# Edge tiles of 128 with the carries added to the end rows, and ScalarE's output steps taken one step later

## The diff under test

A tile takes 128 edges, so that there are 196 tiles in 49 units instead of 200 (199 of them used) in 50, and `B0`, `C0`, `D0` and `E0` come 1, 2, 2 and 2 ticks earlier. There are no spare rows now: the tiles' carries are added by VectorE to copies of the rows 0 and 127 of each tile, which are read from and written back to `h_of_src`. The zeroing of the gathers' buffers goes. In the output, ScalarE's square root, square and copy of the turned rows in step `f` are those of one unit earlier, and TensorE takes the first part of unit `f - 2` ahead of the transposes of unit `f`. Node units still come every second tick.

```diff
@@ -23,9 +23,8 @@
 NO_ROW = 1 << 20
 PAD = float(1 << 20)
 
-VE = 126
-TILES = 200
-TILES_USED = -(-E // VE)
+VE = P
+TILES = -(-E // VE)
 HALF = TILES // 2
 EH = 4
 W = EH * D
@@ -108,7 +107,7 @@
 def edge_rows_in(e):
 
     b = e % RI
-    return sum(16 * (EH - (TILES - TILES_USED) * (i % AU == AU - 1)) for i in range(b, e + 1, RI))
+    return sum(16 * EH for i in range(b, e + 1, RI))
 
 
 def back_rows(u):
@@ -211,8 +210,8 @@
         flags = sb("end_flags", [P, TILES, 2], F32, s_a)
         endc, mask = sb("tile_ends_col", [HALF, 2, 2], F32, s_a), sb("tile_masks", [HALF, 2, 2, TILES], F32, s_a)
         amat, bmat = (sb(n, [HALF, 2, TILES], F32, s_a) for n in ("from_before", "from_after"))
-        flT, flr, fixs = (sb("end_sums_T", [D, 2 * TILES], F32, s_a), sb("end_sums", [HALF, 4, D], F32, s_a),
-                          sb("tile_fixes", [HALF, 4, D], F32, s_a))
+        flT = sb("end_sums_T", [D, 2 * TILES], F32, s_a)
+        flr, fixs, endr = (sb(n, [HALF, 4, D], F32, s_a) for n in ("end_sums", "tile_fixes", "end_rows"))
         srow, gsel = ring("src_row", [P, EH * P], 3, s_a), ring("from_here", [P, EH * P], 2, s_a)
         brow, bparts, brest = (sb(n, [3, 4 * P], F32, s_a) for n in ("bias_rows", "bias_parts", "bias_rest"))
         bpart = sb("bias_part", [3, 4 * P], BF16, s_a)
@@ -286,6 +285,7 @@
         varred, rooted, scaled = sem("varred"), sem("rooted"), sem("scaled")
         normed_e, normed_d = sem("normed_e"), sem("normed_d")
         v_own, a_own = sem("vec_steps"), sem("act_steps")
+        endr_in = sem("endr_in")
         srow_in, drow_in = sems("srow_in", 3), sems("drow_in", 3)
         g_set, searched, counted, pos_set = sem("g_set"), sem("searched"), sem("counted"), sem("pos_set")
         ends_done, ends_out, ends_back, fixes, fixes_out, fixed = (
@@ -408,11 +408,16 @@
                 if g == 12:
                     sync.wait_ge(tail_set, 2)
                     sync.dma_start(by_slot(d_tab)[:, :, D:TW], tail[:, :, :]).then_inc(tail_kept, 16)
+                if g == B0 + 3:
+                    sync.wait_ge(normed_e, AU)
+                    for c in range(2):
+                        for k, row in enumerate((0, VE - 1)):
+                            sync.dma_start(endr[:, 2 * c + k, :], ag[row:row + 1, c * HALF:(c + 1) * HALF, :]).then_inc(endr_in, 16)
                 if g == B0 + 4:
                     sync.wait_ge(fixes_out, 1)
                     for c in range(2):
-                        for k in range(2):
-                            sync.dma_start(ag[VE + k:VE + k + 1, c * HALF:(c + 1) * HALF, :],
+                        for k, row in enumerate((0, VE - 1)):
+                            sync.dma_start(ag[row:row + 1, c * HALF:(c + 1) * HALF, :],
                                            fixs[:, 2 * c + k, :]).then_inc(fixed, 16)
                 m = DENSE_AT.get(g - 9)
                 if m is not None:
@@ -423,11 +428,11 @@
                 u = g - 8 - B0
                 if 0 <= u < AU:
                     sync.wait_ge(x1_e, u + 1)
-                    sync.dma_start(by_tile(d_x1, u), x1e[u % 4][0:VE, 0, :, :]).then_inc(x1_kept[u % 4], 16)
+                    sync.dma_start(by_tile(d_x1, u), x1e[u % 4][:, 0, :, :]).then_inc(x1_kept[u % 4], 16)
                 u = g - 11 - B0
                 if 0 <= u < AU:
                     sync.wait_ge(rows_e, u + 1)
-                    sync.dma_start(by_tile(d_tab, u)[:, :, 0:D], trow[u % 3][0:VE, :, :]).then_inc(t_kept[u % 3], 16)
+                    sync.dma_start(by_tile(d_tab, u)[:, :, 0:D], trow[u % 3][:, :, :]).then_inc(t_kept[u % 3], 16)
                 if g == C0 - 2:
                     for u in range(3):
                         load_ef(u)
@@ -487,11 +492,10 @@
                 index = isrc if e < AU else idst
                 for k in range(EH):
                     t = e % AU * EH + k
-                    if t < TILES_USED:
-                        pool.indirect_dma_start(
-                            out=xe[b][0:VE, 0, k, :], out_offset=None, in_=x,
-                            in_offset=bass.IndirectOffsetOnAxis(ap=index[0:VE, t:t + 1], axis=0),
-                            bounds_check=top, oob_is_err=False).then_inc(edge_in[e % RI], 16)
+                    pool.indirect_dma_start(
+                        out=xe[b][:, 0, k, :], out_offset=None, in_=x,
+                        in_offset=bass.IndirectOffsetOnAxis(ap=index[:, t:t + 1], axis=0),
+                        bounds_check=top, oob_is_err=False).then_inc(edge_in[e % RI], 16)
 
             pool.wait_ge(pos_set, 1)
             pool.wait_ge(tail_kept, 16)
@@ -594,10 +598,6 @@
                 if g == B0 + 3:
                     act.wait_ge(ends_done, AU)
                     act.activation(flT[:, :], pfl[0:D, 0:2 * TILES], ACT.Copy).then_inc(ends_out, 1)
-                if g == B0 + 4:
-                    act.wait_ge(fixes, 1)
-                    act.activation(fixs[:, :, :], pfl[0:HALF, 0:4 * D].rearrange("p (k f) -> p k f", f=D),
-                                   ACT.Copy).then_inc(fixes_out, 1)
 
                 if g - 1 in STAT_NO:
                     act.wait_ge(scaled, STAT_NO[g - 1] + 1)
@@ -718,29 +718,28 @@
                 f = F_STEP.get(g)
                 if f is None:
                     continue
-                u = f - 1
+                u = f - 2
                 if 0 <= u < CU:
                     act.wait_ge(clamped, u + 1)
                     act.activation(qf[u % 3][:, 1, :], qf[u % 3][:, 0, :], ACT.Sqrt).then_inc(rooted_f, 1)
+                u = f - 1
+                if 0 <= u < CU:
+                    act.wait_ge(chained, EH * (u + 1))
+                    wait(act, added, u - 2)
+                    act.activation(sqf[u % 3][:, :, :].rearrange("p c j -> p (c j)"),
+                                   gg[u % RB][:, :, :, :].rearrange("p c t f -> p (c t f)"), ACT.Square).then_inc(squared_f, 1)
+                    act.wait_ge(turned_f, u + 1)
+                    act.activation(hTf[u % 3][:, :], pTo[:, 0:W], ACT.Copy).then_inc(copied_f, 1)
+                    if u == 0:
+                        act.activation(hTx[:, :], pTo[:, 0:P], ACT.Copy).then_inc(hTx_set, 1)
                 u = f - 3
                 if 0 <= u < CU:
                     act.wait_ge(added, u + 1)
                     wait(act, row_put[u % 3], landed(u - NR, u % 3, 3, 16 * EH))
                     act.activation(flat(rowf[u % NR][:, :, :]), pso[u % 2][:, 0:W], ACT.Copy).then_inc(rows_set, 1)
-                u = f
-                if 0 <= u < CU:
-                    act.wait_ge(turned_f, u + 1)
-                    wait(act, added, u - 2)
-                    act.activation(hTf[u % 3][:, :], pTo[:, 0:W], ACT.Copy).then_inc(copied_f, 1)
-                    if u == 0:
-                        act.activation(hTx[:, :], pTo[:, 0:P], ACT.Copy).then_inc(hTx_set, 1)
-                if u == 41:
+                if f == 41:
                     act.wait_ge(base_mm, 1)
                     act.activation(xbase[:, :], pxo[:, 0:D], ACT.Copy).then_inc(base_set, 1)
-                if 0 <= u < CU:
-                    act.wait_ge(chained, EH * (u + 1))
-                    act.activation(sqf[u % 3][:, :, :].rearrange("p c j -> p (c j)"),
-                                   gg[u % RB][:, :, :, :].rearrange("p c t f -> p (c t f)"), ACT.Square).then_inc(squared_f, 1)
 
             act.wait_ge(x_steps, 1)
             act.activation(xs[:, :, :], gx[:, :, :].rearrange("p k (h j) -> p (k h) j", j=HD), ACT.Square).then_inc(x_act, 1)
@@ -936,6 +935,21 @@
                 f = F_STEP.get(g)
                 if f is None:
                     continue
+                if f == 40:
+                    ten.wait_ge(hTx_set, 1)
+                    ten.wait_ge(x1x_in, 16)
+                    ten.wait_ge(g_done, 2 * GROUPS)
+                    rows_out(pxo, hTx, Wv, 1, 1, None)
+                    ten.matmul(pxo[:, 0:P], ident[:, :], flat(x1x[:, :, :]), start=False, stop=True,
+                               skip_group_check=True).then_inc(base_mm, 1)
+                u = f - 2
+                if 0 <= u < CU:
+                    p = pso[u % 2]
+                    ten.wait_ge(back_in[u % RB], back_rows(u))
+                    ten.wait_ge(copied_f, u + 1)
+                    wait(ten, rows_set, u - 1)
+                    rows_out(p, hTf[u % 3], Wv, 1, EH // 2, None)
+                    ten.matmul(p[:, 0:W], ident[:, :], flat(xf[u % RB][:, :, :]), start=False, stop=False, skip_group_check=True)
                 u = f
                 if 0 <= u < CU:
                     ten.wait_ge(back_in[u % RB], back_rows(u))
@@ -945,21 +959,8 @@
                     for j in range(EH // 2):
                         ins = ten.transpose(pTo[:, j * P:(j + 1) * P], thf[u % RB][:, 2 * j:2 * j + 2, :], ident[:, :])
                     ins.then_inc(turned_f, 1)
-                if u == 40:
-                    ten.wait_ge(hTx_set, 1)
-                    ten.wait_ge(x1x_in, 16)
```

(50 more changed lines are left out.)

## The computation

```python
h = relu(layernorm(x))
agg = segment_sum(relu(h[src]), dst)                      # step 1
x = x + relu(relu((h + agg) @ W1 + b1) @ W2 + b2)
h = relu(layernorm(x))                                    # step 2, 8 heads of 8
Q, K, V = relu(h @ Wq + bq), h @ Wk + bk, h @ Wv + bv
norm = deg_inv[src] * deg_inv[dst] * edge_weight
hidden = V * hopwise[0]
for hop in range(3):
    if hop == 0:
        Kj = relu(K[src] + edge_attr)
        M = segment_sum(norm * outer(Kj, V[src]), dst)    # 8 x 8 x 8 per node
    else:
        M = segment_sum(norm * M[src], dst)
    H = einsum("nhi,nhij->nhj", Q, M)
    hidden += hopwise[hop + 1] * H / max(1, rms(H))       # rms over the 8 of a head
out = x + hidden
```

## Baseline

| what | value |
|---|---|
| time, median of 3 runs | 1853.97 us (1852.41 to 1856.8) |
| the profiled execution's own time | 1850.93 us |
| its span | 1849.1 us |
| PE busy | 1360.0 us (74%) |
| DVE (VectorE) busy | 1494.2 us (81%) |
| ACT (ScalarE) busy | 1022.3 us (55%) |
| POOL (GpSimd) busy | 1235.8 us (67%) |
| first gather of the outer products starts | 725.36 us |
| first scatter of the output starts | 1586.38 us |
| last scatter starts | 1839.16 us |

### Profiler output for the unedited kernel

One profiled execution on the slowest core, in us unless ns is written; L12 is line 12 of the kernel. 1 busy time (PEld: TensorE's weight loads), 2 busy tenths in 40 slices (PEclk: granted clock), 3 DMA queues, 4 the chain that ended last, 5 costly groups with the idle time before them and its releaser, 6 DMA issues. The chain is left out here.

```text
span 1849.1 us, 22280 instructions
## 1 busy us (share of the span) xinstructions
PE 1360.0 (74%) x5821; PEld 849.1 (46%) x5821; DVE 1494.2 (81%) x3234; ACT 1022.3 (55%) x2835; POOL 1235.8 (67%) x1191
## 2 busy tenths in 40 slices
PE   3657877778889895778877377777477888777773
PEld 3445666655556663445544133333233344455552
DVE  6857877879998984899999799999355667599994
ACT  4647787758888784454554355554355455423331
POOL 7777776716666622777771677775677756777776
PEclk9777899879997787887886688999899899988887
DMA  4294334235555553899997588887344434366660
GB/s 126 71 56 129 101 101 110 74 81 142 145 135 149 128 129 84 266 315 298 313 312 266 188 294 311 297 313 284 111 126 136 139 114 145 90 169 175 176 175 20
DMA packets 280720, 314.11 MB, mean 170 GB/s; under 512 B 169079, under 2 KB 198639, under 8 KB 268050
## 3 DMA queue, kind: packets, MB, share of 16 engines
q1 hardware_dynamic: 223474, 246.63, 44.4%
q0 software_dynamic: 57120, 66.06, 14.4%
HBM read 214.82 MB, written 161.38 MB: 203 GB/s over the span
## 5 line engine op out<-in xcount | busy, mean ns | idle before, releaser
L925 PE MATMUL bank<-product,ident 128*128 128x512 f32 (+1 forms) x800 | 391.2, 647 | 159.1 <-DVE product L1274 159.1
L529 POOL DMA_INDIRECT state<-state_hop,slot_of_src x392 | 395.5, 1009 | 148.3 <-issue 108.8
L703 ACT ACTIVATE bank<-state,norm 128x512 f32<-128x512 f32 x392 | 251.0, 679 | 202.7 <-DMA state<-state_hop,slot_of_src 188.5
L1274 DVE TENSOR_TENSOR product<-bank,queries 128x512 f32<-128x512 f32 x392 | 260.5, 685 | 120.7 <-ACT bank L703 118.7
L925 PEld LDWEIGHTS bank<-product,ident 128*128 128x128 f32 x800 | 164.1, 210 | 384.2 <-DVE product L1274 193.5
L491 POOL DMA_INDIRECT x_edges<-in_x,dst_tiles x199 | 218.7, 1099 | 144.4 <-DVE x_edges L1189 90.4
L491 POOL DMA_INDIRECT x_edges<-in_x,src_tiles x199 | 226.7, 1139 | 77.6 <-issue 55.8
L505 POOL DMA_INDIRECT row_of_src<-node_rows,pos_int x196 | 195.5, 997 | 117.5 <-DMA node_rows<-row_new 57.5
L545 POOL DMA_INDIRECT out<-rows,dst_out x196 | 193.0, 985 | 59.7 <-issue 58.2
L832 PE MATMUL bank<-dst_steps,from_here 128*128 128x197 f32 x392 | 97.2, 402 | 102.9 <-ACT row_no L645 76.4
L1272 DVE SCALAR_TENSOR_TENSOR acc<-acc,same_as_before,bank 128x512 f32<-128x512 f32 x196 | 144.5, 737 | 16.5 <-ACT bank L703 15.9
(11 more groups left out here) (221 smaller groups left out, 3133.5 us busy)
## 6 DMA issues: line engine op xcount, KB each, us to landing
state_hop<-acc SPq DMA_DIRECT2D x98, 1024.0 KB, 4.7
dst_row<-in_dst_row SPq DMA_DIRECT2D x50, 256.0 KB, 4.2
x_nodes<-in_x SPq DMA_DIRECT2D x49, 256.0 KB, 3.6
src_row<-in_src_row SPq DMA_DIRECT2D x49, 256.0 KB, 3.6
out<-out_rows SPq DMA_DIRECT2D x49, 256.0 KB, 4.5
kv_rows<-kv SPq DMA_DIRECT2D x49, 256.0 KB, 2.6
gg<-head_sums SPq DMA_DIRECT2D x98, 128.0 KB
kv_back<-kv_rows SPq DMA_DIRECT2D x49, 256.0 KB
```

What stands on the lines that cost most here:

```text
L529: pool.indirect_dma_start(out=mg[u % 4][:, k, :], out_offset=None, in_=d_m[hop - 1], in_offset=bass.IndirectOffsetOnAxis(ap=sidx[:, t:t + ...
L703: act.activation(pw[t % len(pw)][:, :], mg[u % 4][:, k, :], ACT.Copy, scale=wn12[:, t:t + 1]).then_inc(weighted, 1)
L925: ins = ten.matmul(ph[:, 0:k * D].rearrange("p (c j) -> p c j", j=HD), ident[:, :], part, start=(r == 0), stop=(r == HD - 1))
L1274: vec.tensor_tensor(ihj(pr[m % 2][:, u % 2 * EH + k, :]), ihj(pw[t % len(pw)][:, :]), over_j(Q[:, t, :]), ALU.mult).then_inc(multiplied, 1)
```

## Measured

The kernel now needs 1.6% less time.

The kernel after takes 1822.26 us (median of 4 runs, 1815.59 to 1826.93), the kernel before 1853.19 us (median of 4 runs): a ratio of 0.9842, with a 95% interval of 0.9815 to 0.9869, or 29 us less (24 to 34 us); by the two medians alone it is 30.9 us. The profiled execution of the kernel after was the shortest of its four: 1815.59 us, with a span of 1812.7 us.

What follows compares the result with a forecast made beforehand. GpSimd was taken to set the end in hop 2 and the output. Hop waits, front and tile fixes gave 1854 - 20 - 7 + 2 = 1829 us, with 1813 to 1845 us 8 times in 10.

Steps and rivals of the forecast that it cites:

- the engine that sets the end: Hop 2 and output: GpSimd sets the end, its gathers and scatters about 1.0 us plus 0.30 us of issue each.
- 20 us of this would come back: Hop 2: of GpSimd's 25.8 us idle in 11 waits for ScalarE to weight an older state, 20 us go.
- the scatters would keep their 252 us: Output: 196 scatters still take some 252 us from the last gather on, and their rows stay ahead of them.
- two waits of ScalarE's output step: Hop 2: ScalarE is late waiting for the same unit's transposes behind TensorE's head sums (46.3 us) and its chain on VectorE.
- one step of the prediction's mechanism: Hop 2: one step later, ScalarE can weight the next two tiles while VectorE is still in its output step.
- VectorE at about 15.2 us for three ticks and GpSimd at 15.7 us: Hop 2: VectorE needs about 15.2 us, GpSimd 15.7 us for three ticks, so nearly all the wait can go.
- The strongest way to the other side: VectorE limits hop 2, nothing of 25.8 us returns, later fixes outweigh the dropped unit: 1858 us; slower was given 0.05.
- 7 us as won by the two edge units that go: Front: one edge unit of each pass goes, with two ticks; less than two mean ticks of 6.5 us saved, taken as 7.
- 2 us as lost again with the tile fixes: Front: tile fixes end late in VectorE's tick, not early in ScalarE's; TensorE already waits 7.2 us for them: 2 us lost.
- savings of both passes: Front: the unit's normalisings, 4 x 0.445 and 4 x 0.430 us, plus the second pass's other set and smaller steps.

Runs made afterwards that it cites:

- the tiles alone: Kernel after with ScalarE's output steps and TensorE's order of before put back, tiles of 128 kept: 1848.22 us, ratio 0.9974 to the kernel before.
- the output alone: Kernel before, tiles of 126, with only the output part of the diff, ScalarE's and TensorE's: 1831.81 us, ratio 0.9895.

## Review

### Why the prediction was right, and where a term was off

**The main cause.** The kernel became faster mainly because ScalarE, inside hop 2, no longer waits for transposes that TensorE makes behind the hop's head sums. Moving ScalarE's copy of these turned (transposed) rows one output step later, and nothing else, took the kernel from 1852.76 to 1831.21 us, 21.5 us less. With the square and the square root moved and the copy left, it took 1849.8 us, which is not told apart from no change. The whole change brought 30.9 us by the medians.

**How a wait of ScalarE becomes time.** The prediction took GpSimd as the engine that sets the end: it issues the hop's gathers at about 1.3 us each and then the 196 scatters, and it stood idle 25.8 us in hop 2 (11 x 0.3 = 3.3 us of it the ordinary gap between two gathers) because ScalarE weighted an older state late. It said that 20 us of this would come back, and that the scatters would keep their 252 us and not run out of rows. All of it held. With the output's steps moved and the tiles left alone, GpSimd's waits for ScalarE fell to 3.0 us in ten ordinary gaps of 0.3 us, the time from the first gather of hop 1 to the last of hop 2 fell from 558.3 to 538.0 us, the scatters took 251.5 us as before, and the kernel was 21 us faster (interval 13 to 26 us).

**Which of the two waits.** The prediction named two waits of ScalarE's output step, for the transposes and for the same unit's chain (its four sums) on VectorE, and did not say which one counts. The trace of before could have told: in one such step the chain ended at 1536.02 us and the transposes let ScalarE go at 1539.65 us. The runs show that the waits for VectorE alone cost GpSimd nothing here. With only the copy moved, ScalarE still waited 35.2 us for VectorE's norms and 12.7 us for its chain in hop 2, yet the output steps came 15.8 and 16.6 us apart in turn, over seven of them GpSimd's gathers and the gaps of 0.30 us behind each filled 113.8 of 113.9 us, and its waits for ScalarE were 2.4 us, again only such gaps.

So one step of the prediction's mechanism was not needed: that ScalarE could weight the next two tiles while VectorE is still in its output step. With only the copy moved ScalarE could not, since it still waited there for VectorE's chain; VectorE's first product behind such a step then waited 1.55 to 1.62 us for ScalarE in the last eight steps of hop 2, where it had waited 2.64 to 7.12 us in the kernel before, and that was enough for GpSimd to find room each time.

**VectorE and GpSimd side by side.** The prediction put VectorE at about 15.2 us for three ticks and GpSimd at 15.7 us, so that GpSimd would set the pace. It does: in the kernel after, no gather of hop 2 waits for ScalarE longer than the 0.3 us that lie between any two of them, and what ScalarE waits for most there are states that have not landed, 99.8 us.

**The strongest way to the other side**, that VectorE limits hop 2 so that nothing comes back, and that later tile fixes delay the second edge pass, did not occur, as the same waits and the next paragraph show.

**The front.** The prediction took 7 us as won by the two edge units that go, and 2 us as lost again with the tile fixes (the end rows with the neighbouring tiles' carries added, which are written back before the second edge pass). With the tiles alone the kernel was 4.5 us faster (interval 0.2 to 9.6 us). In the traces the first gather of the outer products comes at 718.5 and 721.0 us with tiles of 128, and at 723.8 to 729.5 us in the four executions with tiles of 126: 6.9 us between the means (719.8 against 726.6). The size held, the reasons did not:

- The prediction added savings of both passes. The first pass's last normalising comes at 358.6 and 357.6 us with tiles of 128 and at 362.8 to 365.2 us without, some 6 us earlier; from there to the first gather of the outer products it is 359.9 and 363.4 us with them and 359.4 to 365.7 us without. So the first pass has the gain and the second none to be seen. The node units, which keep their every second tick, may be what fills the second pass; that was not tried.
- The loss of 2 us at the fixes was not there. The fixes did end later, as predicted: some 20 and 22 us behind the last normalising, instead of 19.5 us. But from the start of their first write to TensorE's next matmul 5.5 us passed instead of 7.4 to 7.6 us, and TensorE waited 3.7 us for them in the kernel after and 6.4 us with the tiles alone, against 7.0 to 7.3 us in the four executions with tiles of 126. Why these writes landed sooner stays open.

**What is left between 1829 and 1822 us.** In the profiled execution of the kernel after, the stage of the outer products was 7.2 us shorter than before, and the change touches nothing in it. The tiles alone did not shorten it so: it took 288.9 us there, 284.2 us in the kernel after and 289.1 to 291.4 us in the four executions with tiles of 126. That execution was also the fastest of its kernel, by 6.4 us. The tiles alone and the output alone sum to 25.5 us by their medians, the whole measured 30.9 us by its medians (24 to 34 us by the interval of its ratio); the intervals overlap, and whether the halves help each other stays open. That the median came 7 us below the prediction is not traced to any term of it.

### What to carry to other kernels

When side work is placed into another loop's ticks, an engine that serves both should take, at each step, what the other engines finished a step earlier: with one copy moved back by one unit GpSimd's waits for ScalarE in the hop were 2.4 us, all of it ordinary gaps, instead of 25.8 us. Before moving all of a step, look in time at which of its waits ends last; of the three moves of ScalarE here, one alone carried 21.5 us, and the other two together 3 us, which is not told apart from nothing. And follow the freed time to the engine that sets the end: here it came out in full because the queue behind the hop, 196 scatters that take 252 us together, simply began earlier and found its rows ready.

### What the runs showed of the hardware

A gather of 128 rows keeps GpSimd busy for less time than one of 126. This is the same gather in the kernel before and then in the kernel after (min/median/max ns, first and last start in us):

```profile
L491 POOL DMA_INDIRECT x_edges<-in_x,src_tiles x199: 1067/1072/1585, 4.1 to 303.2; - x199
```

```profile
L495 POOL DMA_INDIRECT x_edges<-in_x,src_tiles x196: 991/997/1462, 3.6 to 298.4; - x196
```

The kernel with the tiles of 128 alone shows a median of 1000 ns, and the three other kernels with 126 rows 1071 to 1074 ns. The Trainium skill, in "DMA: Bandwidth & Descriptors" under "Why a DMA increments its semaphore by 16 and not by 1", says that a transfer uses the largest number of engines up to 16 that divides the slowest dimension of both its sides, and names an exception on trn2 for some direct copies issued from GpSimd. By that rule, with the gathered rows as the slowest dimension of both sides, it would be 14 engines for 126 rows and 16 for 128. The traces agree as far as they go: their DMA records have 14 packets of 2304 bytes (nine rows of 256) for each of the 398 gathers of 126 rows and 16 packets of 2048 bytes (eight rows) for each of the 392 gathers of 128 rows, but do not name the engines. No run changed this split alone, so whether it is the reason for the longer time stays open.

By the waits the quicker gathers brought no time in themselves: over both passes GpSimd waited 149.5 us for VectorE and ScalarE in the kernel after, and 115.7 us before, so what they saved was turned into longer waits.
